# Splitting query and output weights on ScalarE instead of GpSimd, a new order of the middle, the last attention output in PSUM, and a shorter second layernorm

## The chip, the cores and the metric

The kernel runs on one Trainium2 chip, on all 8 cores of it at once. Each core has a matrix engine (TensorE, PE in the profile), a vector engine (VectorE, DVE), a scalar engine (ScalarE, ACT), a general engine (GpSimd, POOL) and a queue that issues transfers (SyncE, SP). PSUM is the memory of eight banks in which TensorE leaves its products; SBUF is the large on-chip memory. The time of a run is the device time, in microseconds (us), of the slowest of the 8 cores; lower is better.

## What is computed

A gated cross-attention block followed by a gated mixture-of-adapters layer, in fp32, on 4 batches of 256 tokens of width 512 that attend to 1601 context rows of width 512. The core of the reference:

```python
# 32 query heads of width 128 in 8 groups of 4; one key and one value head per group
q = (layernorm(x) @ Wq + bq).reshape(B, L, 8, 4, 128)
k, v = split(ctx @ Wkv + bkv)                  # (B, 1601, 8, 128) each
attn = softmax(einsum('blkgd,bmkd->bkglm', q, k) / sqrt(128))
o = einsum('bkglm,bmkd->blkgd', attn, v).reshape(B, L, 4096) @ Wo + bo
x = x + tanh(g_xattn) * o

h = layernorm(x)
top2 of softmax(h @ W_router.T), renormalised   # 8 experts
lora = sum over the two experts of weight * (h @ A_e.T) @ B_e.T * 2
x = x + tanh(g_ffn) * (h @ W_base.T + b_base + lora)
```

## The kernel before

Each core takes half of one batch: 128 tokens, with all 32 heads and all 1601 keys. Every product of the attention part is made from split operands: an fp32 matrix is cut into a high part (the value rounded to TensorE's reduced fp32 format, fp32r) and a low part (value minus high part), and a product is three matmuls into one bank, high with low, low with high and high with high (`product`, L1315 to L1317). So every operand, the weights among them, needs one instruction that forms the high part and one that subtracts.

The work runs in eight groups g = 0 to 7, one key/value head and four query heads in each. Of a group TensorE makes: `query(g)` (12 matmuls), four transposes of it, `keys(g, c)` in four chunks c of the context, `scores(g, kt)` for 13 tiles of 128 keys, `values(g, kt)` for the same tiles (3 matmuls each), and `project(g, h)` for four heads (3 each). `value_tile(pair, kt)` makes the value rows of two groups at once (12 matmuls of 256 columns for a tile). TensorE makes group g+1's scores while it makes group g's values.

The other engines stand around it. ScalarE copies score tiles from a ring of three PSUM banks to `scoresT` (`evict`, L543), takes exponentials (`exp`, L574), and forms the high parts of keys, values, queries, probabilities (`p_hi`, L590) and outputs. VectorE keeps the running maximum over score tiles (L858), subtracts it (L943), adds up the exponentials (L959), normalises, and forms low parts (`k_lo`, `q_lo`, `v_lo` L846, `o_lo`). GpSimd forms the low parts of the probabilities (`p_lo`, L412) and, in `split` (L388 high part, L391 low part), both parts of each group's weights: `split_wq`, `split_wk`, `split_wo`, and `split_wv` for a pair. `scores(g, kt)` waits until the running maximum has taken tile kt-3; `evict(g+1, kt)` waits for `p_lo(g, kt)` and the running sum of tile kt; tiles 2u and 2u+1 of `value_tile` are unit u, whose bank is free again once `v_lo` has read it.

No scheduler runs: the order on each engine is written out by hand. It is a prologue for group 0, a loop body for two groups (executed at g = 1, 3, 5 on ACT, DVE and POOL and g = 0, 2, 4 on PE), and an epilogue for groups 6 and 7. Engines meet only by semaphores.

At the end, group 7's output is normalised in two halves of 256 columns into the SBUF tile `q_nat` (`last_normalise`, L982), its high part is made by ScalarE (`last_o_hi`, L563) and its low part by VectorE (`last_o_lo`, L987), which then reads `q_nat` and the high part, both in SBUF. `project(7, h)` waits for the low parts and for the two halves of the split last output weight (`split_wo(7, i)` on GpSimd). `accumulate(7)` (L1002) adds the projection to the residual `acc`. Then the second layernorm: statistics of `acc` (L1268, L1269), variance plus epsilon (L1270), its power -0.5 on GpSimd (L493), the normalised `xn` (L1272), its transposes (L1615), and the router and adapter product (L1623). `keep_warm(n)` is n transposes of the identity into a bank nobody reads: 56 at the start, 34 while the second layernorm runs.

## Time and profile before

| what | value |
|---|---|
| time, median of 3 runs | 373.61 us (373.6 to 373.73) |
| the profiled execution, time | 373.23 us |
| its span on the slowest core (core 2) | 371.7 us |
| spans of the eight cores | 369.5 to 371.7 us |
| TensorE busy | 361.6 us, 97% |
| VectorE busy | 311.3 us, 84% |
| GpSimd busy | 271.4 us, 73% |
| ScalarE busy | 226.7 us, 61% |
| granted TensorE clock | 1.0 on all cores |

Times are read on core 2. A row of a timeline gives the start, the time taken, engine, line, operation, output and inputs, shape, count, and in brackets the idle time before it with what ended it. Matmuls overlap, so their distance from start to start, not their length, says how fast TensorE goes. Groups and their stretches, for orientation: group 0's scores begin at 31.98 us; two groups last 84.6 us after that; group 7's scores begin at 309.67 us, the projection of group 6 at 350.83 us, that of group 7 at 355.19 us, the transposes of the second layernorm at 362.00 us.

### The profile page before, as it was taken

Reading aid. Unit: us, or ns where it says so; the run is one execution under the profiler, and the core shown is the slowest. Engines: PE = TensorE matmul, PEld = TensorE weight load, DVE = VectorE, ACT = ScalarE, POOL = GpSimd, SP = SyncE. Lnnn points to the kernel's source line nnn. Section 1 sums busy time; section 2 is a strip of 40 time slices with the busy share of each in tenths; the row PEclk is TensorE's granted clock in tenths of the full one; section 3 lists DMA queues with packets and bytes.
Section 4 is the critical chain, followed back from the end, with each engine's and each line's share of the span. In section 5 each row is a group of like instructions: output and inputs, shape, how many; then the busy total and the mean of one; then the engine's idle time right before and its main releaser. Section 6 shows DMA issues by size and latency. Waiting matters only on the chain.

```text
span 371.7 us, 7317 instructions; the slowest of 8 cores (369.5 to 371.7 us)
## 1 busy us (share of the span) xinstructions
PE 361.6 (97%) x2007; PEld 309.0 (83%) x2007; DVE 311.3 (84%) x558; ACT 226.7 (61%) x385; POOL 271.4 (73%) x208
## 2 busy tenths in 40 slices
PE   7997999999999999999999999999999999999986
PEld 7996888878888988978887988987888987788774
DVE  1656889999999996779999996769999999989763
ACT  3565649754876394663877295672877288869300
POOL 3161707899898963789898972779898998869921
PEclk9999999999999999999999999999999999999999
DMA  7964131010330060010240060010150030008200
GB/s 171 302 184 182 30 113 31 2 58 0 112 145 3 0 226 31 1 57 2 82 175 0 3 223 33 1 26 34 45 212 2 2 113 3 1 2 236 78 2 29
DMA packets 7208, 27.38 MB, mean 74 GB/s; under 512 B 1152, under 2 KB 1920, under 8 KB 5120
## 3 DMA queue, kind: packets, MB, share of 16 engines
q1 hardware_dynamic: 7168, 26.92, 22.2%
q8 instruction: 17, 0.28, 0.3%
q14 instruction: 23, 0.19, 0.2%
HBM read 26.65 MB, written 0.26 MB: 72 GB/s over the span
## 4 chain that ended last, share of the span: by engine, by line
PE 84%; DMA 5%; DVE 4%; issue 3%; SPq 3%; ACT 1%; DVEq 0%; ACTq 0%
PE psum L1315 27%; PE psum L1316 27%; PE psum L1317 27%; DMA bo_rows<-in_bo 5%; PE psum L1364 2%; SPq L318 1%; DVE psum L959 1%; PE psum L1344 1%; DVE last_oT_lo L987 1%; ACT scoresT L543 0%; DVE running_max L858 0%; PE psum L1623 0%; ACT k_hi L513 0%; SPq L332 0%; DVE f_out L1307 0%
## 5 line engine op out<-in xcount | busy, mean ns | idle before, releaser
L412 POOL TENSOR_TENSOR pT_lo<-scoresT,pT_hi 128x512 fp32r<-128x512 f32 (+1 forms) x104 | 132.7, 1303 | 54.4 <-ACT pT_hi L590 54.1
L543 ACT ACTIVATE scoresT<-psum 128x512 f32<-128x512 f32 (+1 forms) x104 | 61.2, 596 | 24.6 <-PE psum L1317 16.3
L590 ACT ACTIVATE pT_hi<-scoresT 128x512 fp32r<-128x512 f32 (+1 forms) x104 | 62.4, 626 | 14.6 <-PE psum L1317 13.9
L574 ACT ACTIVATE scoresT<-scoresT 128x1024 f32<-128x1024 f32 (+1 forms) x64 | 55.7, 895 | 22.0 <-DVE scoresT L943 21.8
L858 DVE TENSOR_TENSOR running_max<-psum,running_max 128x512 f32<-128x512 f32 (+1 forms) x88 | 59.9, 681 | 7.7 <-ACT scoresT L543 5.9
L959 DVE TENSOR_TENSOR psum<-psum,scoresT 128x512 f32<-128x512 f32 x88 | 60.8, 691 | 2.5 <-DVE psum L959 0.5
L943 DVE TENSOR_TENSOR scoresT<-scoresT,psum 128x1024 f32<-128x1024 f32 (+1 forms) x64 | 62.1, 1010 | 0.6 <-PE psum L1364 0.3
L1315 PE MATMUL psum<-wv_hi,ctx_lo 128*128 128x256 f32 (+1 forms) x208 | 58.3, 280 | 0.0
L1317 PE MATMUL psum<-wv_hi,ctx_hi 128*128 128x256 f32 (+1 forms) x208 | 58.1, 280 | 0.0
L1316 PE MATMUL psum<-wv_lo,ctx_hi 128*128 128x256 f32 (+1 forms) x208 | 58.0, 279 | 0.0
L1315 PE MATMUL psum<-ctx_hi,wk_lo 128*128 128x512 f32 (+2 forms) x128 | 44.8, 350 | 0.0
L1316 PE MATMUL psum<-ctx_lo,wk_hi 128*128 128x512 f32 (+2 forms) x128 | 44.3, 346 | 0.0
L1317 PE MATMUL psum<-ctx_hi,wk_hi 128*128 128x512 f32 (+2 forms) x128 | 44.0, 344 | 0.0
L1315 PE MATMUL psum<-q_hi,k_lo 128*128 128x512 f32 (+1 forms) x104 | 41.3, 397 | 2.5 <-DVE q_lo L839 1.9
L1315 PE MATMUL psum<-pT_hi,v_lo 128*128 128x512 f32 (+1 forms) x104 | 41.7, 401 | 0.6 <-DVE v_lo L846 0.6
L1316 PE MATMUL psum<-q_lo,k_hi 128*128 128x512 f32 (+1 forms) x104 | 41.0, 395 | 0.0
L1316 PE MATMUL psum<-pT_lo,v_hi 128*128 128x512 f32 (+1 forms) x104 | 41.0, 394 | 0.0
L1317 PE MATMUL psum<-q_hi,k_hi 128*128 128x512 f32 (+1 forms) x104 | 41.0, 394 | 0.0
L1317 PE MATMUL psum<-pT_hi,v_hi 128*128 128x512 f32 (+1 forms) x104 | 40.8, 392 | 0.0
L1316 PEld LDWEIGHTS psum<-wv_lo,ctx_hi 128*128 128x128 f32 (+1 forms) x208 | 38.3, 184 | 1.6
L1315 PEld LDWEIGHTS psum<-wv_hi,ctx_lo 128*128 128x128 f32 (+1 forms) x208 | 38.2, 184 | 1.4
L1317 PEld LDWEIGHTS psum<-wv_hi,ctx_hi 128*128 128x128 f32 (+1 forms) x208 | 38.2, 184 | 0.0
(152 smaller groups left out, 712.3 us busy)
## 6 DMA issues: line engine op xcount, KB each, us to landing
wq_raw<-in_Wq SPq DMA_DIRECT2D x8, 1024.0 KB, 9.6
wo_raw<-in_Wo SPq DMA_DIRECT2D x7, 1024.0 KB, 6.4
wk_raw<-in_Wk SPq DMA_DIRECT2D x8, 256.0 KB, 2.9
wv_raw<-in_Wv SPq DMA_DIRECT2D x4, 512.0 KB, 3.7
ctx_raw<-in_ctxT SPq DMA_DIRECT2D x4, 512.0 KB, 11.4
last_wo_raw<-in_Wo SPq DMA_DIRECT2D x1, 1024.0 KB, 7.0
ctx_raw<-in_ctxT SPq DMA_DIRECT2D x2, 321.0 KB, 14.9
ctx_raw<-in_ctxT SPq DMA_DIRECT2D x2, 256.0 KB, 4.8
```

What stands on the lines that cost most here:

```text
L318: sp.dma_start(ctx_chunk(ctx_raw, c)[:, ks, 0:valid], part[:, ks, :]).then_inc(ctx_ld[c][i], 16)
L412: pool.tensor_tensor(lo[0:n, :], sT[0:n, kt, :], f32(hi[0:n, :]), ALU.subtract)\
L543: act.activation(sT[0:n, kt, :], bank(kt % S_RING)[0:n, :], ACT.Copy).then_inc(s_ev, 1)
L574: act.activation(part, part, ACT.Exp).then_inc(ex_s, 1)
L590: act.activation(p_slot(g, kt)[0][0:n, :], sT[0:n, kt, :], ACT.Copy).then_inc(p_hi_s, 1)
L858: dve.tensor_tensor(rmax[0:n, :], bank(kt % S_RING)[0:n, :], so_far, ALU.max).then_inc(mx_s, 1)
L943: dve.tensor_tensor(part, part, bank(B_M)[0:n, :].unsqueeze(1) .to_broadcast([n, len(STEPS[b]), QW]), ALU.subtract).then_inc(sub_s, 1)
L959: dve.tensor_tensor(sum_bank(g) if kt < KT - 1 else csum[:, :], sum_bank(g), sT[:, kt, :], ALU.add)\
L1315: nc.tensor.matmul(o, a[1], b[0], start=first, stop=False)
L1316: nc.tensor.matmul(o, a[0], b[1], start=False, stop=False)
L1317: ins = nc.tensor.matmul(o, a[0], b[0], start=False, stop=last)
L1364: ins = nc.tensor.transpose(o, source, ident[:, :])
```

## The change

1. **Weights.** `split_wq` and `split_wo` on GpSimd lose their first instruction. ScalarE gets `wq_hi`, `wo_hi` and `last_wo_hi`, which form the high parts of the query weights (groups 1 to 7) and of all output weights, two halves each; GpSimd waits for them and subtracts. `wk` and `wv` stay as they were.
2. **Order.** The hand-written lists of all four engines are new from group 0 to the end: the same operations, in other places.
3. **Start.** The 56 warm transposes become 32, then the first two quarters of `keys(0, 0)`, 12 more, the last two quarters, 8 more. `k_hi(0, 1)`, `q_hi(0)` and some low parts stand elsewhere.
4. **Last output.** `last_normalise` writes to two PSUM half banks (banks 3 and 0) instead of `q_nat`; `last_o_hi` and `last_o_lo` read them there, and VectorE takes the halves one after the other.
5. **Second layernorm.** The last accumulation also leaves its row sum (`accum_out`). One small instruction makes minus the mean, the next adds it to `acc`: `xn` is now only centred. The statistics follow behind, and 1/std is applied later: to the difference of the two best router values and, with the gate, in the last instruction (`tg_rstd`). 19 warm transposes stand where 34 were.

```diff
         def split_wq(g, i):
-
             if g < KVH:
-                split(wq_raw, wq, wq_ld, wq_hi_s, wq_split, 2 * (g - 1) + i, g, slice(2 * i, 2 * i + 2))
+                half = slice(2 * i, 2 * i + 2)
+                pool.wait_ge(wq_hi_s, 2 * (g - 1) + i + 1)
+                pool.tensor_tensor(wq[1][:, half, :], wq_raw[:, half, :], f32(wq[0][:, half, :]), ALU.subtract)\
+                    .then_inc(wq_split, 1)
...
+        def wq_hi(g, i):
+            if g < KVH:
+                half = slice(2 * i, 2 * i + 2)
+                act.wait_ge(wq_ld, 16 * (g + 1))
+                act.activation(wq[0][:, half, :], wq_raw[:, half, :], ACT.Copy).then_inc(wq_hi_s, 1)
+
+        def wo_hi(g, i):
+            half = slice(2 * i, 2 * i + 2)
+            act.wait_ge(wo_ld, 16 * (g + 1))
+            act.activation(wo[0][:, half, :], wo_raw[:, half, :], ACT.Copy).then_inc(wo_hi_s, 1)
+
+        def last_wo_hi(i):
+            half = slice(2 * i, 2 * i + 2)
+            act.wait_ge(last_wo_ld, 16)
+            act.activation(wo7[0][:, half, :], wo7_raw[:, half, :], ACT.Copy).then_inc(last_wo_hi_s, 1)
...
         def last_normalise(i):
...
-            dve.tensor_tensor(q_nat[:, half], pv_bank(KVH - 1)[:, half], rrow[:, half], ALU.mult).then_inc(on_s, 1)
+            dve.tensor_tensor(last_o_bank(i), pv_bank(KVH - 1)[:, half], rrow[:, half], ALU.mult).then_inc(on_s, 1)
...
-            dve.scalar_tensor_tensor(oT7[1][:, half], q_nat[:, half], bv[:, KVH - 1:KVH],
+            dve.scalar_tensor_tensor(oT7[1][:, half], last_o_bank(i), bv[:, KVH - 1:KVH],
                                      f32(oT7[0][:, half]), ALU.add, ALU.subtract).then_inc(o_split, 1)
...
+        def last_accumulate():
+            dve.wait_ge(o_mm, KVH)
+            dve.wait_ge(o_add, KVH - 1)
+            dve.scalar_tensor_tensor(acc[:, :], u_bank(KVH - 1), tg[:, 0:1], acc[:, :], ALU.mult, ALU.add,
+                                     accum_out=f_mean[:, 0:1]).then_inc(o_add, 1)
...
-        step(dve.bn_stats(stats[:, :], acc[:, :]))
-        step(dve.bn_aggr(mv[:, :], stats[:, :]))
-        dve.tensor_scalar(veps[:, :], mv[:, 1:2], EPS, None, ALU.add).then_inc(f_var, 1)
-        dve.wait_ge(f_rstd, 1)
-        dve.tensor_scalar(xn[:, :], acc[:, :], mv[:, 0:1], rstd[:, :], ALU.subtract, ALU.mult)\
-           .then_inc(f_xn_s, 1)
+        step(dve.tensor_scalar(f_mean[:, 1:2], f_mean[:, 0:1], -1.0 / DM, None, ALU.mult))
+        dve.tensor_scalar(xn[:, :], acc[:, :], f_mean[:, 1:2], None, ALU.add).then_inc(f_xn_s, 1)
+        dve.bn_stats(stats[:, :], acc[:, :]).then_inc(f_stat, 1)
         dve.wait_ge(f_tr, 2)
         dve.tensor_copy(f_xT[:, 2:4, :].rearrange("p k t -> p (k t)"), bank(3, 2 * P)).then_inc(f_xT2_s, 1)
-
+        dve.wait_ge(f_stat, 1)
+        dve.bn_aggr(mv[:, :], stats[:, :]).then_inc(f_stat, 1)
+        dve.wait_ge(f_stat, 2)
+        dve.tensor_scalar(veps[:, :], mv[:, 1:2], EPS, None, ALU.add).then_inc(f_var, 1)
 
         dve.wait_ge(f_ra, 1)
         step(dve.max(sm[:, 24:32], bank(1, EXPERTS)))
-        dve.tensor_tensor(sm[:, 0:1], sm[:, 25:26], sm[:, 24:25], ALU.subtract).then_inc(f_nm, 1)
+        dve.wait_ge(f_rstd, 1)
+        dve.tensor_scalar(sm[:, 0:1], sm[:, 25:26], sm[:, 24:25], rstd[:, :], ALU.subtract, ALU.mult).then_inc(f_nm, 1)
...
-        keep_warm(56)
-        keys(0, 0)
+        keep_warm(32)
+        for half in range(2):
+            for k in range(half * DC // 2, (half + 1) * DC // 2):
+                keys_part(0, 0, k)
+            keep_warm(12 - 4 * half)
...
-        keep_warm(34)
+        keep_warm(19)
```

Three places show how the order moves. The first is VectorE in the loop, while group g's sums are folded and group g+1's maxima run; L846 (before) and L891 (after) is `v_lo`, and its 65x256 form is unit 6, the last of a pair; L858 and L903 are the running maximum. Before:

```order
L858 TENSOR_TENSOR running_max<-psum,running_max 128x512
L879 TENSOR_REDUCE psum<-block_transposed 128x16
L858 TENSOR_TENSOR running_max<-psum,running_max 128x512
L884 COPY swapped_row<-psum 64x16
L885 COPY swapped_row<-psum 64x16
L887 TENSOR_TENSOR psum<-psum,swapped_row 128x16
L846 TENSOR_TENSOR v_lo<-psum,v_hi 128x512
L858 TENSOR_TENSOR running_max<-psum,running_max 128x512
L893 COPY swapped_row<-psum 32x16 x3
L894 COPY swapped_row<-psum 32x16
L896 TENSOR_TENSOR row_of_four<-psum,swapped_row 128x16
L846 TENSOR_TENSOR v_lo<-psum,v_hi 65x256
```

After:

```order
L891 TENSOR_TENSOR v_lo<-psum,v_hi 128x512 x2
L1004 TENSOR_TENSOR psum<-psum,scoresT 128x512
L903 TENSOR_TENSOR running_max<-psum,running_max 128x512
L988 TENSOR_TENSOR scoresT<-scoresT,psum 65x512
L1004 TENSOR_TENSOR psum<-psum,scoresT 128x512
L903 TENSOR_TENSOR running_max<-psum,running_max 128x512
L1004 TENSOR_TENSOR column_sum<-psum,scoresT 128x512
L920 STREAM_TRANSPOSE block_transposed<-column_sum 128x512
L903 TENSOR_TENSOR running_max<-psum,running_max 128x512
L924 TENSOR_REDUCE psum<-block_transposed 128x16
L891 TENSOR_TENSOR v_lo<-psum,v_hi 65x256
L903 TENSOR_TENSOR running_max<-psum,running_max 128x512 x2
```

Unit 5 moved ahead of three sums and unit 6 ahead of the fold's copies. The second place is ScalarE at the end of group 7; `last_wo_hi` is the high part of the last output weight. Before:

```order
L574 ACTIVATE scoresT<-scoresT 65x512
L590 ACTIVATE pT_hi_115<-scoresT 128x512
L590 ACTIVATE pT_hi_117<-scoresT 128x512
L590 ACTIVATE pT_hi_119<-scoresT 65x512
L569 ACTIVATE inverse_rows<-psum 128x512
L551 ACTIVATE oT_hi<-psum,biases 128x512
L557 ACTIVATE inverse_rows<-psum 128x256 x2
L563 ACTIVATE last_oT_hi<-q_nat,biases 128x256 x2
```

After:

```order
L585 ACTIVATE scoresT<-scoresT 65x512
L631 ACTIVATE last_wo_hi<-last_wo_raw 128x1024
L601 ACTIVATE pT_hi_117<-scoresT 128x512
L580 ACTIVATE inverse_rows<-psum 128x512
L601 ACTIVATE pT_hi_119<-scoresT 65x512
L562 ACTIVATE oT_hi<-psum,biases 128x512
L631 ACTIVATE last_wo_hi<-last_wo_raw 128x1024
L568 ACTIVATE inverse_rows<-psum 128x256 x2
L574 ACTIVATE last_oT_hi<-psum,biases 128x256 x2
```

The last weight's two halves stand between the probabilities of tiles 10 to 12 and the two inverses. The third place is VectorE from the last output to the transposes of the second layernorm. Before:

```order
L982 TENSOR_TENSOR q_nat<-psum,inverse_rows 128x256 x2
L987 SCALAR_TENSOR_TENSOR last_oT_lo<-q_nat,biases,last_oT_hi 128x256 x2
L992 TENSOR_SCALAR tanh_gate_b_base<-b_base_rows,tanh_gates 128x512
L1002 SCALAR_TENSOR_TENSOR acc<-psum,tanh_gates,acc 128x512 x2
L1268 BN_STATS stats<-acc 128x6
L1269 BN_AGGR mean_var<-stats 128x2
L1270 TENSOR_SCALAR var_eps<-mean_var 128x1
L1272 TENSOR_SCALAR xn<-acc,mean_var,rstd 128x512
```

After:

```order
L1032 SCALAR_TENSOR_TENSOR last_oT_lo<-psum,biases,last_oT_hi 128x256
L1037 TENSOR_SCALAR tanh_gate_b_base<-b_base_rows,tanh_gates 128x512
L1047 SCALAR_TENSOR_TENSOR acc<-psum,tanh_gates,acc 128x512
L1053 SCALAR_TENSOR_TENSOR acc,f_mean<-psum,tanh_gates,acc 128x512
L1325 TENSOR_SCALAR f_mean<-f_mean 128x1
L1326 TENSOR_SCALAR xn<-acc,f_mean 128x512
L1327 BN_STATS stats<-acc 128x6
L1329 COPY f_xT<-psum 128x256
L1331 BN_AGGR mean_var<-stats 128x2
```

The statistics moved from in front of `xn` to behind it.

## Rows read from the trace of the kernel before

**Rows 1.** The page, busy time of each engine (us, share of the span)
```profile
PE 361.6 (97%) x2007; PEld 309.0 (83%) x2007; DVE 311.3 (84%) x558; ACT 226.7 (61%) x385; POOL 271.4 (73%) x208
```

**Rows 2.** Waits of PE (us in total, times, longest us)
```profile
PE psum L1315 <- DVE q_lo L839: 1.9, 1, 1.9
...
PE psum L1315 <- DVE last_oT_lo L987: 1.3, 1, 1.3
PE psum L1315 <- DVE v_lo L846: 0.6, 3, 0.2
PE psum L1315 <- DVE running_max L858: 0.5, 2, 0.3
```

**Rows 3.** Start: VectorE's accumulator start, waiting for a transfer
```profile
30.11 0.75 DVE L1009 SCALAR_TENSOR_TENSOR acc<-bo_rows,tanh_gates,x_in 128x512 f32<-128x512 f32 x1 [1.99 <-DMA bo_rows<-in_bo]
```

**Rows 4.** Busy time in two groups, one stretch of 84.6 us
```profile
134.00:218.60 84.60, 84.41 (x466) 72.29 (x465) 74.04 (x138) 53.06 (x90) 67.68 (x49) 1.00 0.18 63
```

**Rows 5.** Groups of instructions by shape: busy us, mean ns
```profile
L391 POOL TENSOR_TENSOR wo_lo<-wo_raw,wo_hi 128x1024 fp32r<-128x1024 f32 x14 | 33.8, 2413 | 2.1
...
L388 POOL TENSOR_SCALAR wq_hi<-wq_raw 128x1024 fp32r<-128x1024 f32 x14 | 14.8, 1054 | 10.5 <-DMA wq_raw<-in_Wq 10.5
...
L504 ACT ACTIVATE ctx_hi<-ctx_raw 128x1024 fp32r<-128x1024 f32 x2 | 2.0, 1046 | 0.0
...
L826 DVE SCALAR_TENSOR_TENSOR k_lo<-psum,biases,k_hi 128x256 fp32r<-128x256 f32 x8 | 3.7, 457 | 0.0
```

**Rows 6.** Timelines, end of a pair: PE, then VectorE
```profile
166.58 0.39 PE L1317 MATMUL psum<-pT_hi,v_hi 128*128 128x512 f32 x1
167.16 0.47 PE L1315 MATMUL psum<-pT_hi,v_lo 65*128 65x512 f32 x1 [0.19 <-DVE v_lo L846]
...
166.49 0.42 DVE L846 TENSOR_TENSOR v_lo<-psum,v_hi 65x256 fp32r<-65x256 f32 x1
```

**Rows 7.** Timelines, group 7: PE, then GpSimd
```profile
316.08 0.47 PE L1315 MATMUL psum<-q_hi,k_lo 128*128 128x512 f32 x1 [0.26 <-DVE running_max L858]
...
331.12 16.43 POOL L412 TENSOR_TENSOR pT_lo<-scoresT,pT_hi 128x512 fp32r<-128x512 f32 x13 [3.69 <-ACT pT_hi L590]
```

**Rows 8.** Timelines, last output: VectorE, GpSimd, PE
```profile
352.50 2.83 DVE L987 SCALAR_TENSOR_TENSOR last_oT_lo<-q_nat,biases,last_oT_hi 128x256 fp32r<-128x256 f32 x2 [0.43 <-ACT last_oT_hi L563]
...
352.26 2.39 POOL L391 TENSOR_TENSOR last_wo_lo<-last_wo_raw,last_wo_hi 128x1024 fp32r<-128x1024 f32 x1
...
350.83 0.47 PE L1315 MATMUL psum<-wo_hi,oT_lo 128*128 128x512 f32 x1 [0.16 <-issue]
...
355.19 0.46 PE L1315 MATMUL psum<-last_wo_hi,last_oT_lo 128*128 128x512 f32 x1 [1.32 <-DVE last_oT_lo L987]
...
358.06 3.88 PE L1344 MATMUL psum<-ident 128*128 128x128 f32 x34
```

**Rows 9.** Timelines, second layernorm: VectorE, GpSimd, PE
```profile
358.39 0.75 DVE L1002 SCALAR_TENSOR_TENSOR acc<-psum,tanh_gates,acc 128x512 f32<-128x512 f32 x1 [2.01 <-PE psum L1317]
359.25 0.69 DVE L1268 BATCH_NORM_STATS2 stats<-acc 128x6 f32<-128x512 f32 x1
...
360.33 0.15 DVE L1270 TENSOR_SCALAR var_eps<-mean_var 128x1 f32<-128x1 f32 x1
361.31 0.55 DVE L1272 TENSOR_SCALAR xn<-acc,mean_var,rstd 128x512 f32<-128x512 f32 x1 [0.82 <-POOL rstd L493]
362.74 0.42 DVE L1275 COPY f_xT<-psum 128x256 f32<-128x256 f32 x1 [0.88 <-PE psum L1615]
364.31 0.17 DVE L1279 MAX8 f_small<-psum 128x8 f32<-128x8 f32 x1 [1.15 <-PE psum L1623]
...
360.63 0.57 POOL L493 TENSOR_TENSOR rstd<-var_eps,half_neg 128x1 f32<-128x1 f32 x1 [5.98 <-DVE var_eps L1270]
362.12 1.27 POOL L497 TENSOR_TENSOR f_x_bias<-acc,tanh_gate_b_base 128x512 f32<-128x512 f32 x1 [0.92 <-DVE xn L1272]
...
362.00 0.63 PE L1615 MATMUL psum<-ident,xn 128*128 128x128 f32 x4
```

More of the change, by code:

```diff
@@ L707, in _ @@
-                k_hi(g + 1, 3)
-                p_hi(g, 2)
-                evict(g + 1, 0)
-                for kt in range(3, 6):
+                for kt in range(2, 4):
+                    p_hi(g, kt)
+                exp(g, 3)
+                k_hi(g + 1, 3)
+                for kt in range(0, 2):
+                    evict(g + 1, kt)
+                exp(g, 4)
+                p_hi(g, 4)
+                evict(g + 1, 2)
+                exp(g, 5)
+                p_hi(g, 5)
+                exp(g, 6)
@@ L711, in _ @@
+                for kt in range(3, 5):
+                    evict(g + 1, kt)
+                wo_hi(g, 0)
+                for kt in range(6, 8):
                     p_hi(g, kt)
-                for kt in range(1, 4):
+                for kt in range(5, 8):
                     evict(g + 1, kt)
-                p_hi(g, 6)
-                for b in range(5, 7):
-                    exp(g, b)
-                v_hi((g + 1) // 2, 0)
-                for kt in range(4, 6):
-                    evict(g + 1, kt)
@@ L720, in _ @@
-                p_hi(g, 7)
-                exp(g, 7)
-                p_hi(g, 8)
-                for kt in range(6, 8):
-                    evict(g + 1, kt)
-                for kt in range(9, 11):
-                    p_hi(g, kt)
-                evict(g + 1, 8)
+                p_hi(g, 8)
+                exp(g, 7)
+                p_hi(g, 9)
+                evict(g + 1, 8)
+                p_hi(g, 10)
+                wo_hi(g, 1)
+                v_hi((g + 1) // 2, 0)
+                evict(g + 1, 9)
@@ L748, in _ @@
+                for kt in range(2, 4):
+                    p_hi(g + 1, kt)
                 k_hi(g + 2, 2)
@@ L1055, in _ @@
         x_lo()
-        k_lo(0, 0)
+        for c in range(0, 2):
+            k_lo(0, c)
         for i in range(0, 2):
             ctx_lo(2, i)
+        ctx_lo(3, 0)
         q_bias(0)
@@ L1061, in _ @@
         q_lo(0)
-        k_lo(0, 1)
-        for i in range(0, 2):
-            ctx_lo(3, i)
-        for kt in range(1, 4):
+        v_lo(0, 1)
+        ctx_lo(3, 1)
+        v_lo(0, 2)
+        k_lo(0, 2)
+        for kt in range(1, 8):
             running_max(0, kt)
-        k_lo(0, 2)
-        v_lo(0, 1)
-        running_max(0, 4)
         k_lo(0, 3)
-        for kt in range(5, 8):
-            running_max(0, kt)
-        v_lo(0, 2)
         for kt in range(8, 10):
@@ L1102, in _ @@
         running_max(1, 2)
-        for kt in range(5, 7):
+        for kt in range(5, 9):
             running_sum(0, kt)
         running_max(1, 3)
-        k_lo(1, 3)
-        for kt in range(7, 9):
-            running_sum(0, kt)
         for g in range(KVH - 2):
```

487 lines of the change are left out of this document (257 added, 230 removed).

## The prediction, made before the changed kernel ran

> **What bounds the kernel now.** I read the page's busy times first: TensorE is busy 97% of the span, the next engine, VectorE, 84%, GpSimd 73% and ScalarE 61% [rows 1]. So TensorE's stream of matmuls is the bound, and since the change leaves the number of its products as it is, it can bring only what TensorE now stands still, plus the tail behind the last projection, where TensorE has no products of its own to make. Then I read TensorE's waits [rows 2]: 1.9 us at the start, three of 0.2 us for `v_lo`, two for the running maximum, 1.3 us for the last output's low part. Between group 0's scores and the last projection these are 2.4 us of idle time. A wait costs more than its idle time: in [rows 6] the matmul behind a 0.19 us wait starts 0.58 us after the one before it, while matmuls of 512 columns otherwise start 0.23 to 0.24 us apart (the twelve of the last projection take 2.87 us from 355.19 to 358.06, [rows 8]). So each of the three costs 0.35 us.
>
> The busy shares also say what the change is not: GpSimd, which is relieved, is no bound over the middle. In the 84.6 us of two groups it is busy 67.7 us, ScalarE 53.1 us, VectorE 74.0 us, and TensorE 84.4 us [rows 4].
>
> The sum is made against the profiled execution: 373.23 us, span 371.7 us on core 2, 1.5 us around it; the median of the three runs, 373.61 us, lies 0.4 us above, and I carry the difference over to it.
>
> **The weights.** GpSimd loses 30 instructions, 14 each for query and output weights and 2 for the last, at 1.05 us [rows 5]: 31.6 us, of 271.4. ScalarE gains 30 of the same shape; its own copy of 128x1024 from SBUF took 1.05 us as well [rows 5], so 226.7 becomes about 258 us, 69% of the span. In a pair of groups that is 8 more, 8.4 us: 53.1 becomes 61.5 of 84.6 us, and GpSimd falls to about 59. The cover of the moved work is ScalarE's idle time, 31 us a pair before, 23 after. Queued behind each of these copies are evictions, exponentials and high parts, and a score tile evicted 1.05 us late holds the ring of three banks on which TensorE's scores wait. If the cover is gone, each such copy costs up to 1.05 us; if it is there, nothing. GpSimd's halves of a weight come 3.5 us each now (1.05 and 2.4, [rows 5]) and 2.4 then. Nobody waits for them now, so this brings nothing by itself. Value: 0; bounds -0.2 to +2.
>
> **The middle.** All orders are new, so I went through one pair of groups and the last group, with the durations of the rows, and put each wait of TensorE beside its producer. In the loop, `v_lo` of unit 6 now stands behind the fold's first reduction instead of behind its copies, some 2 us ahead of where TensorE's products of tile 12 need the shared engine's result, and TensorE makes value tile 12 earlier. The three waits go: 3 x 0.35 = 1.04 us. What is late next, by the same walk: the low part of the key chunk 1, since `keys(g, 3)` now follows `keys(g, 2)` at once (0.6 us to spare), and `values(g, 12)` of odd groups behind `p_lo` (0.1 to 0.2 us to spare), three times each. Value: -1.0; bounds -1.1 to +1 (each of the six places late by one 0.35 us restart is +2.1, and -1.1 + 2.1 = +1).
>
> **Group 7.** Two waits for the running maximum [rows 2, 7] go in my walk: value tiles 9, 10 and 11 stand between the last score tiles, so VectorE has 1.4 us more for each of three. Each costs 0.4 us with its restart (0.25 idle here, 0.19 above), and a third pause without a row lies between them: 1.1 us. It cannot be much more, for another chain is near: GpSimd's 13 low parts of group 7 run 16.43 us without a gap from 331.12 us [rows 7], up to 347.55. They would begin 0.6 us later, at 331.7: GpSimd's second half of `wo_lo` waits for ScalarE's `wo_hi(6, 1)`, which stands behind a value unit, and takes 2.4 us [rows 5]. So the last low part is ready at 348.15; three matmuls, the spread of the inverses and `o_lo` behind it take 1.7 us, and the projection of group 6 starts at 349.85 instead of 350.83 [rows 8]. Value: -1.0; bounds 0 (the chain slips by 1 us, as `inverse_rows` now stands ahead of `p_hi(7, 12)`) to -1.1.
>
> **The last output.** First the rows: two instructions of 128x256 took 2.83 us together, and the first was in work from 352.50 to 354.94, just until GpSimd's subtraction of the last weight (352.26 to 354.65) had ended; `k_lo` of the same size, which reads PSUM and one SBUF tile, takes 0.46 us [rows 5, 8]. GpSimd was at such subtractions beside it all through the kernel, so reading PSUM is what frees it. The Trainium skill, SBUF — State Buffer, "Who interferes with whom", has the rule: a VectorE instruction with two SBUF inputs and a GpSimd instruction that reads SBUF exclude each other for a whole instruction, and one with at most one SBUF input does not contend; by that rule, the trace agrees. With both halves at 0.46 us, and normalise, high part and low part of half 0 done about 2.1 us after the inverses' matmuls, the low part is ready at 352.0, before TensorE ends group 6's projection: 12 matmuls at 0.23, 349.85 + 2.8 = 352.65. Half 1 is ready at 353.4 and needed at 354.05; the last weight's low halves at 350.5 and 352.9. So projection 7 starts 2.8 us after projection 6, not 4.36 [rows 8]: -1.56, and its first matmul without a restart -0.07. Value: -1.6; bounds -1.6 to 0 (none of it, if something else keeps the half late).
>
> **The second layernorm.** Now 3.61 us pass from the start of the last accumulation to the transposes (358.39 to 362.00, [rows 9]). After it: accumulation 0.75, a handoff 0.1 (359.15 to 359.25 now), the small scaling 0.15 (the 128x1 row), 0.1, `xn` 0.55, and 0.14 to TensorE: 1.8 us. The statistics 0.69, their two small steps and GpSimd's 0.57 leave the path. `accum_out` is in no row; between nothing and one more small instruction, 0.15; I take 0, as it writes one value a row. TensorE's 19 warm transposes end 2.07 us after the projection (0.109 each: 34 of them fill 3.88 us now, the length of the last one included, [rows 8]) and the transposes are wanted at 2.1: no wait. The clock was granted 1.0 here and no row shows it fall. Value: -1.8; bounds -1.8 to -1.6.
>
> Behind the transposes, VectorE makes statistics, copy, aggregate and variance, GpSimd the power: counted from the transposes the copy ends at 1.16 (0.74 + 0.42), variance at 1.5, the power at 2.25; the best two router values are there at 2.48 (2.31 + 0.17), as now. So 1/std is 0.2 us early: 0. `tg_rstd` is hidden behind the expert transposes.
>
> **The start.** Core 2 waits at its first scores for `q_lo`, behind `gated_residual`, which waits for a transfer until 30.11 us [rows 3]. No transfer is moved, and the warm transposes only fill: 0 on this core; other cores may gain 0.3 us and are not the slowest. Value 0; bounds -0.4 to +0.3.
>
> **Sum.** -1.0 - 1.0 - 1.6 - 1.8 = -5.4 us: 373.2 becomes 367.8, and 373.6 becomes **368.2 us**.
>
> **The rivals.**
> - *A collision on the small steps* (chance 0.14). GpSimd's `f_x_bias`, 1.27 us, ran from 362.12, when VectorE had only `xn` behind it and a PSUM copy [rows 9]. It now follows the power: from 2.26 to 3.53 us after the transposes, over the router's small SBUF instructions, of which the difference of the best two (at 2.6) is on the path. Blocked until 3.55, it gives 0.95 us back: 369.2 us. For it: the 2.44 us above is this very case. Against: the new instruction has one tensor input of one element a row; no row has such a one beside GpSimd. The same section of the Trainium skill counts `tensor_scalar` among the instructions that can take both ports, and the collision would follow by it if it does at one element; no run here shows that yet.
> - *New waits in the middle* (0.22). ScalarE, 16% fuller in a pair, or the 0.1 to 0.6 us margins above turn out short. Three to six restarts of 0.35 us: +1.0 to +2.1, so 369.2 to 370.3 us. Against: my walk found none; for: all its margins are thinner than a handoff or two.
> - *The half buys nothing* (0.05): the last output still waits, 369.8 us.
> - *ScalarE becomes the late engine* (0.04), the slower end. Two wide copies stand before `o_hi` and exponentials in the loop, two before a group's last evictions. If every group's last eviction slips so far that the maximum, the exponentials and then the values come late, each of the seven group turns costs up to 1.05 us: +7.4 - 5.4 = +2.0, 375.6 us. It outweighs the gain from 0.8 us a turn. Against: by the walk the maximum is found 0.5 us earlier than now, not later.
> - *The order gains nothing and half of the tail is eaten* (0.04): within 0.2% of now, 373 us.
>
> **How the numbers follow.** The forecast, 368.2 us with its own range 367.2 to 369.0, has 0.51. The range of 8 in 10 reaches over the collision and the new waits: 367.2 to 370.6 us; outside are the two last rivals and a little on the low side. A measurement of this kernel can tell about 0.2%, 0.75 us, from no change. Faster by more: 0.92; within: 0.04; slower: 0.04.
>
> **What would show it.** In the changed profile: TensorE's waits without `v_lo` and without the last output's low part; ScalarE near 258 us, GpSimd near 240; the low part of the last output 0.46 us twice; 1.8 us from the last accumulation to the transposes; the difference of the router values about 0.28 us behind the maximum (not 1.2, the collision); the start at 31.98 us unchanged on a core that waits for `bo_rows`. New lines of 0.2 us each for `p_lo`, `k_lo` or the running maximum among TensorE's waits would make the second rival right, and idle time of TensorE that evictions end would make the fourth.

## The result, and the profile after

The changed kernel takes **367.81 us** (median of 4 runs, 367.27 to 368.42), the kernel before, run beside it, 373.67 us (4 runs, 373.60 to 374.02). The ratio is 0.9842, with a 95% interval of 0.9821 to 0.9863. The forecast was 368.2 us, in a range of 367.2 to 370.6. The profiled execution took 367.27 us, its span 365.7 us on core 6, where before had 371.7 us on core 2. Every core was granted the full clock in both. (Some later runs had one die at a lower clock; every ratio below leaves such runs out, but a median or a highest time may contain them.)

Busy times of the page, the answer to [rows 1]; then TensorE's waits (us in total, times, longest us), the answer to [rows 2]:

```profile
PE 357.9 (98%) x1988; PEld 307.0 (84%) x1988; DVE 309.9 (85%) x561; ACT 254.0 (69%) x415; POOL 240.1 (66%) x178
```

```profile
PE psum L1404 <- POOL ident L382: 1.9, 1, 1.9
PE psum L1375 <- POOL wq_lo L431: 1.5, 2, 1.3
PE psum L1682 <- ACT f_xT L850: 0.4, 1, 0.4
PE psum L1424 <- DVE column_sum L1004: 0.3, 1, 0.3
PE psum L1424 <- DVE row_max L977: 0.3, 1, 0.3
PE psum L1424 <- DVE running_max L903: 0.2, 1, 0.2
```

`v_lo`, the last output and the first `q_lo` are gone from the list. At the start stands a new wait, for the low part of group 0's query weight; in group 7 its transposes (L1424) wait newly for the column sum and for the running maximum. Busy time in the same stretch of two groups as in [rows 4], with the same columns:

```profile
134.00:218.60 84.60, 84.60 (x470) 73.09 (x469) 74.75 (x139) 61.05 (x100) 60.02 (x41) 1.00 0.21 67
```

ScalarE has 8.0 us more and GpSimd 7.7 us less (the walk had 8.4), and TensorE is busy in every microsecond of it.

**Where the 6.0 us went.** The starts of six matmuls divide the span of a core into seven stages: the first scores; the query products of group 7; the scores of group 7; the projections of groups 6 and 7; the warm transposes; the end. For each kernel this is its slowest core; each figure is the difference of two starts of the PE timeline, and the column before the span is the time from the first warm transpose to the last instruction, taken before the span is rounded.

| kernel | first scores at | to query 7 | to scores 7 | to projection 6 | to projection 7 | to warm transposes | to the end | span |
|---|---|---|---|---|---|---|---|---|
| before | 31.98 | 267.48 | 10.21 | 41.16 | 4.35 | 2.87 | 13.64 | 371.7 |
| **changed** | 31.72 | 265.76 | 10.21 | 40.57 | 2.88 | 2.77 | 11.84 | 365.7 |
| b_psum | 31.84 | 267.59 | 10.17 | 41.18 | 2.87 | 2.77 | 13.65 | 370.1 |
| b_ln | 31.48 | 267.42 | 10.21 | 41.19 | 4.30 | 2.85 | 11.83 | 369.3 |
| b_tail | 31.85 | 267.50 | 10.17 | 41.17 | 2.88 | 2.77 | 11.82 | 368.2 |
| b_mid_act | 32.33 | 268.70 | 10.22 | 42.01 | 4.29 | 2.85 | 13.66 | 374.1 |
| a_mid_pool | 29.57 | 276.38 | 13.90 | 40.58 | 2.87 | 2.78 | 11.83 | 377.9 |
| a_wo_pool | 31.38 | 267.68 | 11.05 | 40.50 | 2.88 | 2.82 | 11.83 | 368.1 |
| a_last_pool | 31.63 | 265.81 | 10.19 | 40.58 | 2.86 | 4.27 | 11.97 | 367.3 |
| a_vlo6_late | 32.85 | 268.02 | 10.21 | 40.58 | 2.88 | 2.78 | 11.86 | 369.2 |
| a_qnat | 31.25 | 265.83 | 10.19 | 40.58 | 3.64 | 3.05 | 11.91 | 366.4 |
| a_best | 30.59 | 265.77 | 10.21 | 40.77 | 2.88 | 2.77 | 12.02 | 365.0 |
| a_head | 30.68 | 265.74 | 10.22 | 40.58 | 2.88 | 2.78 | 11.88 | 364.8 |
| a_again (= changed) | 31.85 | 265.83 | 10.23 | 40.57 | 2.87 | 2.77 | 11.84 | 366.0 |

So the change gives -0.26 at the start, -1.72 in the loop, -0.59 in group 7, -1.47 and -0.10 around the last projection, and -1.8 behind it. Where the granted clock stays at 1.00, the short stages repeat to 0.1 us and the loop to 0.2 us from core to core and from run to run (the loop of b_mid_act, with 0.9, is the exception); the first column does not, and it is what makes medians scatter. This table, more than the ratios, separates causes of one microsecond.

**The last output**, VectorE and GpSimd, the answer to [rows 8]:

```profile
350.01 0.48 DVE L1032 SCALAR_TENSOR_TENSOR last_oT_lo<-psum,biases,last_oT_hi 128x256 fp32r<-128x256 f32 x1 [0.73 <-ACT last_oT_hi L574]
...
351.56 0.48 DVE L1032 SCALAR_TENSOR_TENSOR last_oT_lo<-psum,biases,last_oT_hi 128x256 fp32r<-128x256 f32 x1 [0.72 <-ACT last_oT_hi L574]
```

```profile
346.67 4.75 POOL L450 TENSOR_TENSOR last_wo_lo<-last_wo_raw,last_wo_hi 128x1024 fp32r<-128x1024 f32 x2
```

The first low part runs in the middle of GpSimd's subtraction (346.67 to 351.42) and takes 0.48 us.

**The second layernorm**, VectorE, GpSimd and PE, the answer to [rows 9]:

```profile
354.24 0.75 DVE L1053 SCALAR_TENSOR_TENSOR acc<-psum,tanh_gates,acc 128x512 f32<-128x512 f32 x1 [1.14 <-PE psum L1377]
354.92 0.08 DVE L1053 DVE_READ_ACCUMULATOR acc<-psum,tanh_gates,acc 128x1 f32 x1
355.11 0.15 DVE L1325 TENSOR_SCALAR f_mean<-f_mean 128x1 f32<-128x1 f32 x1
355.37 0.49 DVE L1326 TENSOR_SCALAR xn<-acc,f_mean 128x512 f32<-128x512 f32 x1
...
358.31 0.17 DVE L1336 MAX8 f_small<-psum 128x8 f32<-128x8 f32 x1 [0.80 <-PE psum L1682]
358.66 0.27 DVE L1338 TENSOR_SCALAR f_small<-f_small,rstd 128x1 f32<-128x1 f32 x1 [0.18 <-DVE f_small L1336]
```

```profile
357.65 0.56 POOL L504 TENSOR_TENSOR rstd<-var_eps,half_neg 128x1 f32<-128x1 f32 x1 [6.23 <-DVE var_eps L1333]
358.18 1.26 POOL L508 TENSOR_TENSOR f_x_bias<-acc,tanh_gate_b_base 128x512 f32<-128x512 f32 x1
```

```profile
356.00 0.63 PE L1674 MATMUL psum<-ident,xn 128*128 128x128 f32 x4
```

From the start of the last accumulation to the transposes it is 1.76 us (354.24 to 356.00), where it was 3.61. The row sum costs a row of its own, the accumulator's read of 0.08 us. The difference of the router's two values ran from 358.66 to 358.93, inside GpSimd's `f_x_bias` (358.18 to 359.44).

### The profile page after: what moved, and what is told of

Same layout as the page of the kernel before. It is cut to its first block, busy times and chain, and to the rows that moved or that the text cites. A ratio compares the mean times of both kernels' runs of the same rounds, so it can differ in the third digit from the quotient of the medians.

```text
span 365.7 us, 7284 instructions; the slowest of 8 cores (364.3 to 365.7 us)
## 1 busy us (share of the span) xinstructions
PE 357.9 (98%) x1988; PEld 307.0 (84%) x1988; DVE 309.9 (85%) x561; ACT 254.0 (69%) x415; POOL 240.1 (66%) x178
## 4 chain that ended last, share of the span: by engine, by line
PE 87%; DVE 4%; issue 3%; DMA 2%; ACT 1%; POOL 1%; SPq 1%; DVEq 0%; ACTq 0%; POOLq 0%
PE psum L1375 28%; PE psum L1376 28%; PE psum L1377 28%; DMA ctx_raw<-in_ctxT 2%; PE psum L1424 2%; DVE psum L1004 2%; POOL wq_lo L431 1%; PE psum L1404 1%; ACT wq_hi L610 0%; PE psum L1682 0%; DVE scoresT L988 0%; ACT scoresT L585 0%; DVE f_out L1367 0%; PE psum L1689 0%; SPq L324 0%
## 5 line engine op out<-in xcount | busy, mean ns | idle before, releaser
L585 ACT ACTIVATE scoresT<-scoresT 128x1024 f32<-128x1024 f32 (+1 forms) x64 | 57.3, 900 | 16.5 <-DVE scoresT L988 16.5
L903 DVE TENSOR_TENSOR running_max<-psum,running_max 128x512 f32<-128x512 f32 (+1 forms) x88 | 59.8, 680 | 8.5 <-ACT scoresT L554 7.2
L438 POOL TENSOR_TENSOR wq_lo<-wq_raw,wq_hi 128x1024 fp32r<-128x1024 f32 x14 | 33.5, 2406 | 14.8 <-ACT wq_hi L621 14.8
```

The costliest lines, as they stand in the source:

```text
L438: pool.tensor_tensor(wq[1][:, half, :], wq_raw[:, half, :], f32(wq[0][:, half, :]), ALU.subtract)\
L585: act.activation(part, part, ACT.Exp).then_inc(ex_s, 1)
L903: dve.tensor_tensor(rmax[0:n, :], bank(kt % S_RING)[0:n, :], so_far, ALU.max).then_inc(mx_s, 1)
```

## The experiments

Names with b_ are edits of the kernel before, names with a_ are edits of the changed kernel. Each chip ran the kernel before beside them: 372.72 us beside b_psum, b_ln, a_mid_pool and a_last_pool, 373.53 beside b_tail, b_mid_act, a_vlo6_late and a_best, 372.66 beside a_wo_pool, a_qnat, a_head and a_again.

### The parts of the tail, each alone

**b_psum**: the kernel before with the last output in PSUM.

```diff
-            dve.tensor_tensor(q_nat[:, half], pv_bank(KVH - 1)[:, half], rrow[:, half], ALU.mult)
+            dve.tensor_tensor(last_o_bank(i), pv_bank(KVH - 1)[:, half], rrow[:, half], ALU.mult)
...
-        for k in range(0, 2):
-            last_normalise(k)
-        for k in range(0, 2):
-            last_o_lo(k)
+        last_normalise(0)
+        last_o_lo(0)
+        last_normalise(1)
+        last_o_lo(1)
```

> The kernel before with the last output in PSUM half banks and its halves taken one after the other, and nothing else. Theory (the low part in SBUF is shut out by GpSimd's subtraction of the last weight): the two low parts take 0.46 us each instead of 2.83 together, the projection of group 7 starts 2.8 to 2.9 us after that of group 6 instead of 4.36: -1.5 us, 372.1 to 372.2. Rival (something else keeps the half late, or a PSUM bank costs as much): 373.5 to 373.7.

Measured: 371.55 us, ratio 0.9956 (0.9935 to 0.9976). In the table only the two columns around projection 7 differ from before, by -1.48 and -0.10.

**b_ln**: the kernel before with the mean from the accumulation.

```diff
-        step(dve.bn_stats(stats[:, :], acc[:, :]))
-        step(dve.bn_aggr(mv[:, :], stats[:, :]))
+        step(dve.tensor_scalar(f_mean[:, 1:2], f_mean[:, 0:1], -1.0 / DM, None, ALU.mult))
+        dve.tensor_scalar(xn[:, :], acc[:, :], f_mean[:, 1:2], None, ALU.add).then_inc(f_xn_s, 1)
...
-        keep_warm(34)
+        keep_warm(19)
```

> The kernel before with the second layernorm of the changed kernel (row sum from the accumulation, centred xn, statistics behind it, 19 warm transposes) and nothing else. Theory: 2.1 us instead of 3.94 from the last projection's end to the transposes, and nothing given back behind them: -1.8 us, 371.8. Rival (GpSimd's sum of residual and bias blocks the router's small steps): -0.9 us, 372.8.

Measured: 370.83 and 370.72 us in its two undisturbed runs, too few for an interval. Only the last stage differs, 11.83 for 13.64 us.

**b_tail**: the kernel before with both edits, b_psum and b_ln.

> The kernel before with the two changes of the tail alone (last output in PSUM halves, mean from the accumulation). If they add, as the prediction has them: -1.6 and -1.8, so -3.4 us, a ratio of 0.991. Rival, they share a cause (the same standing still, counted twice): about -2 us, 0.995. The rest of the change's 5.9 us, about 2.5, would then be owed to the new order of the middle and of group 7.

Measured: 370.11 us, ratio 0.9928 (0.9894 to 0.9962). By the table the two stages are those of b_psum and b_ln, -1.57 and -1.8: they add, and the rival of a shared cause falls. What is left of the 6.0 us belongs to the loop and to group 7.

### The last output back in SBUF

**a_qnat**: the changed kernel, the halves in `q_nat` again, in the new order.

```diff
-            dve.tensor_tensor(last_o_bank(i), pv_bank(KVH - 1)[:, half], rrow[:, half], ALU.mult)
+            dve.tensor_tensor(q_nat[:, half], pv_bank(KVH - 1)[:, half], rrow[:, half], ALU.mult)
```

> The changed kernel with the last output's halves back in SBUF (q_nat); the order normalise, low part, normalise, low part stays. If VectorE's low part (two SBUF inputs) and GpSimd's subtraction of the last weight shut each other out, last_o_lo of half 0 starts at 350.01 us as now and ends only after GpSimd's second subtraction, at 351.42 + 0.4, so TensorE's last projection waits 0.8 to 0.9 us, and half 1 another 0.2: +1.1 us, ratio to the changed kernel 1.003. If PSUM is only a faster source: the low part takes some 0.1 us more, and within 0.3 us of the changed kernel.

Measured: 368.43 us, ratio 0.9904 (0.9874 to 0.9934), beside 0.9893 for the changed kernel on that chip; the times can't tell them apart, the stages can: +0.76 and +0.28, so +1.04 us. The timelines of VectorE and GpSimd:

```profile
349.60 1.63 DVE L1032 SCALAR_TENSOR_TENSOR last_oT_lo<-q_nat,biases,last_oT_hi 128x256 fp32r<-128x256 f32 x1 [0.76 <-ACT last_oT_hi L574]
351.15 0.41 DVE L1027 TENSOR_TENSOR q_nat<-psum,inverse_rows 128x256 f32<-128x256 f32 x1
352.33 0.48 DVE L1032 SCALAR_TENSOR_TENSOR last_oT_lo<-q_nat,biases,last_oT_hi 128x256 fp32r<-128x256 f32 x1 [0.76 <-ACT last_oT_hi L574]
```

```profile
346.20 4.75 POOL L450 TENSOR_TENSOR last_wo_lo<-last_wo_raw,last_wo_hi 128x1024 fp32r<-128x1024 f32 x2
```

The first half takes 1.63 us and ends 0.3 us behind GpSimd's subtraction (350.95); the second, with GpSimd idle, takes 0.48 us from the same SBUF tile. So SBUF is no slower a source: the two engines shut each other out. By the Trainium skill, SBUF — State Buffer, "Who interferes with whom", a VectorE instruction with two SBUF inputs and one of GpSimd that reads SBUF do so for a whole instruction, and the trace agrees.

### The high parts back on GpSimd

**a_mid_pool**: in the changed kernel, the high parts of the query weights of groups 1 to 7 and of the output weights of groups 0 to 6 go back to GpSimd, each just ahead of its low part.

```diff
-                pool.wait_ge(wq_hi_s, 2 * (g - 1) + i + 1)
-                pool.tensor_tensor(wq[1][:, half, :], wq_raw[:, half, :], f32(wq[0][:, half, :]), ALU.subtract)
+                split(wq_raw, wq, wq_ld, wq_hi_s, wq_split, 2 * (g - 1) + i, g, slice(2 * i, 2 * i + 2))
```

> The changed kernel with the high parts of the query weights (groups 1 to 7) and of the output weights of groups 0 to 6 back on GpSimd, at the place of their low parts; the last output weight stays on ScalarE. Theory of the prediction (nobody waits for these weights, so moving them is worth nothing by itself): within 0.5 us of the changed kernel, 367.5 to 368.3. Rival (the new order lives on GpSimd's relief: low parts of the probabilities come late): 369 us or more, with TensorE waiting for p_lo or for the weights.

Measured: **379.81 us**, ratio 1.0191 (1.0163 to 1.0220): 12 us slower than the changed kernel (13 by the two ratios), and slower than the kernel before. This was the miss that taught most. TensorE's waits, first row, and the timeline of GpSimd behind the scores of an odd group:

```profile
PE psum L1365 <- POOL wq_lo L397: 8.2, 6, 1.8
```

```profile
117.51 1.05 POOL L394 TENSOR_SCALAR wo_hi<-wo_raw 128x1024 fp32r<-128x1024 f32 x1
118.71 2.40 POOL L397 TENSOR_TENSOR wo_lo<-wo_raw,wo_hi 128x1024 fp32r<-128x1024 f32 x1
...
128.20 1.05 POOL L394 TENSOR_SCALAR wq_hi<-wq_raw 128x1024 fp32r<-128x1024 f32 x1
129.40 2.37 POOL L397 TENSOR_TENSOR wq_lo<-wq_raw,wq_hi 128x1024 fp32r<-128x1024 f32 x1
```

The new order puts all four halves, `wo` and then the next `wq`, behind group g's 13 low parts in one block, right ahead of the products that read them. In the changed kernel the block takes 9.5 us, and the halves of `wq_lo` are ready 2.6 and 1.6 us before TensorE wants them; with the high parts in it, it takes 14.3 us, and TensorE waits 0.92 and 1.79 us:

```profile
128.49 0.47 PE L1365 MATMUL psum<-wq_hi,xT_lo 128*128 128x512 f32 x1 [0.92 <-POOL wq_lo L397]
...
131.91 0.47 PE L1365 MATMUL psum<-wq_hi,xT_lo 128*128 128x512 f32 x1 [1.79 <-POOL wq_lo L397]
```

On the cores that kept the full clock (core 2: 273.29 and 12.34 us for the two columns, +9.7) a pair costs 3.2 us. On core 1 it costs 4.8 (+14.3), since there the granted clock fell as well, as the stretches of its PE show (us, busy, clock, DMA share, GB/s):

```profile
126.00:133.00 7.00, 4.28 (x17) 0.98 0.43 150
133.00:137.00 4.00, 4.00 (x20) 0.62 0.39 102
137.00:141.00 4.00, 4.00 (x19) 1.00 0.46 162
```

```profile
132.45 0.45 PE L1367 MATMUL psum<-wq_hi,xT_hi 128*128 128x512 f32 x1
132.70 0.63 PE L1365 MATMUL psum<-wq_hi,xT_lo 128*128 128x512 f32 x1
133.13 0.63 PE L1366 MATMUL psum<-wq_lo,xT_hi 128*128 128x512 f32 x1
```

Behind a stretch in which TensorE was busy 4.28 of 7 us, matmuls of 512 columns start 0.43 us apart instead of 0.23: 1.2 GHz for some 3 us, then 2.4 GHz again.

What this run shows is the price of the new order with the high parts in this one place. The kernel before has three halves, not four, in the block ahead of the query products (118.71 to 129.48 us), and TensorE, which starts them at 130.17 us, waits for none. An order of GpSimd that keeps the high parts and puts one half of `wo` behind `wq` was not tried, and might have cost less.

**a_wo_pool**: half the dose: in the changed kernel the output weights' high parts of groups 0 to 6 alone go back to GpSimd.

> The changed kernel with only the output weights' high parts (groups 0 to 6, 14 copies) back on GpSimd; the query weights' stay with ScalarE. This is half the dose of the run that gave both back and cost 12 us. In the changed kernel GpSimd's low parts of the query weight end 2.6 us (first half) and 1.6 us (second half) before TensorE wants them, in each odd group (126.95 and 129.32 us against 129.54 and 130.95). If the cost is these margins being overrun, two copies of 1.05 us ahead of them use 2.1 us: the first half is in time, the second 0.5 us late, three times: +1.7 us with the restarts, about 369.5 us, ratio to the kernel before 0.9888, granted clock 1.0. If the cost were spread over all copies (contention for SBUF), half of 12 us: 374 us, 1.0005. If a short wait of TensorE is enough to lower its clock to 0.96 of full speed in a stretch, as in that run, +5 us: 372.7.

Measured: 369.77 us, ratio 0.9926 (0.9901 to 0.9951). TensorE's waits:

```profile
PE psum L1371 <- POOL wq_lo L438: 1.8, 3, 0.6
```

Three waits of 0.6 us, one an odd group, clock 1.00; the stages are +1.9 and +0.84, so 0.9 us for each, 2.8 in all. The mechanism of the margins holds: half the copies cost 2.8 us, where all cost 9.7 to 14.3; each wait was 0.1 us longer than worked out and cost 0.3 us above its idle time. The rival of a cost spread evenly over all copies falls (it would be half of 9.7 to 14.3 us), and so does the rival in which waits this short lower the clock.

**a_last_pool**: the changed kernel with only the last weight's high parts back on GpSimd.

> The changed kernel with only the last output weight's high part back on GpSimd. GpSimd ends its last low part of a probability at 346.7 us and would need 7.1 us more for the weight instead of 4.75, so the second half would be there at about 353.9 while TensorE wants it at 352.5: +1.4 us, 369.2. Rival, as the prediction had it (the weights' move brings nothing by itself): no change, 367.8.

Measured: 367.80 us, ratio 0.9862 (0.9832 to 0.9891). The interval overlaps the changed kernel's, so the times do not show the +1.4 us expected. The stage does, on all eight cores: TensorE waits inside the last projection, which takes 4.23 to 4.29 us instead of 2.77. On this core:

```profile
353.88 0.47 PE L1371 MATMUL psum<-last_wo_hi,last_oT_lo 128*128 128x512 f32 x1 [1.26 <-POOL last_wo_lo L397]
```

**b_mid_act**: the other way round, the kernel before with the 28 copies on ScalarE, which I placed into its gaps, every other order left alone but for one half of `wo_lo`.

```diff
+                wq_hi(g + 1, 1)
+                for i in range(0, 2):
+                    wo_hi(g - 1, i)
                 o_hi(g - 1)
```

> The kernel before, in which ScalarE instead of GpSimd forms the high parts of the query weights of groups 1 to 7 and of the output weights of groups 0 to 6 (28 copies of 128x1024); every other order stays, but for GpSimd's first half of the output weight of group 6, which moves four low parts later. The prediction's step (the relief of GpSimd brings nothing by itself, nobody waits for the weights in the kernel before): within 0.6 us of the kernel before, TensorE's waits for v_lo, running maximum and the last output's low part as they were. Rival, by the run in which the changed kernel gave these copies back to GpSimd and became 12 us slower: the relief is worth something in any order, 2 us or more faster. Second rival: ScalarE's copies displace evictions in an order not laid out for them, 1 us or more slower, with new waits of TensorE that evictions or the running maximum end.

Measured: 375.21 us, ratio **1.0047** (1.0013 to 1.0081). Waits of TensorE:

```profile
PE psum L1346 <- DVE running_max L889: 0.9, 4, 0.3
PE psum L1346 <- DVE v_lo L877: 0.8, 3, 0.3
```

The three waits for `v_lo` stay, two more for the running maximum come, and group 7 takes 0.85 us longer: there a copy of `wo_hi` starts 5.29 us behind the group's first scores, so the next eviction starts 6.76 us behind them where it was 5.82, and VectorE stands still 0.95 us before the running maximum that needs it. Moving the work brings nothing in the old order and costs 0.4 to 1.3 us in the loop, by core. A better placing might have cost less; a gain could only come from waits for GpSimd's weights, and the old order has none.

### The place of v_lo

**a_vlo6_late**: the changed kernel with `v_lo` of unit 6 behind the sum of quarters again, ahead of the inverse.

```diff
                 sum_quadrant(g - 1)
-                v_lo((g + 1) // 2 - 1, 6)
...
                 sum_quarters(g - 1)
+                v_lo((g + 1) // 2 - 1, 6)
                 inverse(g - 1)
```

> The changed kernel with one VectorE instruction put back in each pair of groups: v_lo of unit 6 behind the fold's copies and the sum of quarters (before the shared engine's result), instead of behind the fold's first reduction. If the three waits for v_lo of the kernel before came from this place, and the margin in the trace is as read (values of tile 12 start at 165.2 us; the quarters end at 165.3, then 0.42 for the instruction and 0.1 to 0.2 to TensorE), each of three pairs waits 0.7 to 0.8 us: three waits for v_lo, +2.4 us, ratio to the changed kernel 1.0065. Rival, the waits went because TensorE's own order changed and not this place: no wait, within 0.4 us of the changed kernel.

Measured: 370.50 us, ratio 0.9923 (0.9888 to 0.9957); the loop takes 268.02 us instead of 265.76, **+2.26**. VectorE, then PE:

```profile
167.16 0.42 DVE L891 TENSOR_TENSOR v_lo<-psum,v_hi 65x256 fp32r<-65x256 f32 x1
```

```profile
167.84 0.47 PE L1375 MATMUL psum<-pT_hi,v_lo 65*128 65x512 f32 x1 [0.53 <-DVE v_lo L891]
```

Three waits of 0.53 us cost 0.75 us each: the idle time and 0.22 us more. The place of this one instruction makes the waits, as the walk had it.

### Group 7 and the start

**a_best**: `v_lo` and `v_hi` of the last unit behind the first two probabilities of group 7, to close a gap of 0.43 us in GpSimd's chain; and the first query weight's low parts on VectorE. Two more things move at the start: `gated_residual`, which waits for `bo_rows`, goes behind `k_lo(0, 2)`, and ScalarE's `tanh_gates` behind `q_hi(0)`; ScalarE's list in group 7 changes with VectorE's.

```diff
         x_normalised()
+        wq0_lo(0)
+        wq0_lo(1)
         x_lo()
+        wq0_lo(2)
+        wq0_lo(3)
...
-        v_lo((g + 1) // 2, 6)
         subtract_max(g + 1, 3)
+        v_lo((g + 1) // 2, 6)
```

> The changed kernel with two small changes meant to improve it. First, at the start the low parts of the first query weight move from GpSimd to VectorE, two before the low part of x and two behind it, the gated residual behind the next low key part, and the gates' tanh behind q_hi on ScalarE: if the first scores are late because GpSimd's subtraction and VectorE's shut each other out (2.24 us instead of 1.30 for one of them on core 6 of the changed kernel), the first scores start at 29.8 us on all cores instead of 30.3 to 31.7, -0.5 to -1.9 us. Second, in group 7 VectorE's and ScalarE's last value unit stand behind the first two probabilities: the 0.43 us pause in GpSimd's chain of low parts goes, -0.4 us. Together about 366.3 us, ratio 0.9805 to the kernel before. Rival: something else holds the start (the transfer of the query weight, which lands late), then nothing there, 367.4 us, 0.9833.

Measured: 366.54 us, ratio 0.9821 (0.9792 to 0.9851). GpSimd's low parts in group 7:

```profile
328.86 15.15 POOL L418 TENSOR_TENSOR pT_lo<-scoresT,pT_hi 128x512 fp32r<-128x512 f32 x12 [0.24 <-ACT pT_hi L599]
344.31 1.26 POOL L418 TENSOR_TENSOR pT_lo<-scoresT,pT_hi 65x512 fp32r<-65x512 f32 x1 [0.30 <-ACT pT_hi L599]
```

The gap of 0.43 us is gone, another of 0.30 us stands ahead of the last low part, for `p_hi(7, 12)`, and GpSimd ends its 13 low parts 39.0 us behind the group's scores, as in the changed kernel (346.71 there). Group 7 is 0.20 us *longer* (40.77). Its column sum starts 37.23 us behind the scores instead of 37.03, and TensorE waits 0.35 us for it instead of 0.26, and 0.20 us newly for group 6's inverse. In neither kernel does TensorE wait in group 7 for a low part of GpSimd: what it waits for there are VectorE's maxima, sums and inverse.

**a_head**: the start of a_best alone. **a_again**: the changed kernel itself, on the same chip.

> The changed kernel with the start's part of the last run alone (the first query weight's low parts on VectorE), without its change in group 7, which had cost 0.2 us there instead of bringing 0.4. The first scores start at 29.8 to 30.7 us as in that run, group 7 takes 40.57 us: slowest core 0.9 us earlier than the changed kernel, 0.2 us better than that run, about 366.4 us. Rival: what was gained in that run was a chip's or a core's luck, and the first scores scatter from 30 to 32 us again: 367.4.

> The changed kernel itself, on the same chip as the three others: 0.9842 of the kernel before, and the start of the first scores between 30 and 32 us by core, another core being the slowest than in its first profile, if the start is an accident of which of two instructions comes first.

Measured: 366.23 us, ratio 0.9842 (0.9822 to 0.9863) for a_head; 367.61 us, 0.9893 (0.9846 to 0.9940) for a_again. The profiles show what differs. In a_again core 0 has a span of 363.4 us and core 6 of 366.0 us. The first query weight's low parts on GpSimd, core 0 and then core 6, and VectorE on core 6:

```profile
18.04 5.05 POOL L431 TENSOR_TENSOR wq_lo<-wq_raw,wq_hi 128x512 fp32r<-128x512 f32 x4 [1.72 <-ACT wq_hi L610]
```

```profile
20.13 6.04 POOL L431 TENSOR_TENSOR wq_lo<-wq_raw,wq_hi 128x512 fp32r<-128x512 f32 x4 [3.23 <-ACT wq_hi L610]
```

```profile
23.81 4.18 DVE L863 TENSOR_TENSOR ctx_lo<-ctx_raw,ctx_hi 128x1024 fp32r<-128x1024 f32 x3 [0.20 <-ACT ctx_hi L515]
```

On core 6 the weight came 2.1 us later, so the last of the four fell on VectorE's context subtraction, and one shut the other out for 1.0 us; its first scores start at 31.85 us, core 0's at 29.23, so most of the 2.6 us between them is the late weight itself. With the start of a_head all cores start between 29.80 and 30.68, also core 4, where the weight came late too (its first high part starts at 19.21 us, and at 19.35 on core 6 of a_again). The twelve profiled kernels without this start, the kernel before among them, had their slowest first scores at 31.2 to 32.9 us, the two with the new one both at 30.7. Spans of a_head are 363.9 to 364.8 us. So a_head ends 1.2 us earlier than a_again in the profiles, 1.4 in the medians; the two intervals overlap a little, and I call it the better version, likely and not proven. Which of its edits does it is open: it moves the four low parts off GpSimd, and it also takes the wait for `bo_rows`, on which the slowest core of the kernel before stood, out of the way of `q_lo`.

## Why the prediction was right, and where not

**The bound** (TensorE's stream; only its standing still and the tail can be won) held: with the change TensorE is without a pause in the loop, and every large difference in the table is a wait of TensorE, a lower clock of it (a_mid_pool), or lies ahead of the first scores or behind its last product. The total, 5.9 us for 5.4, is closer than its terms: the middle brought 0.7 us more than forecast and group 7 0.4 us less, and that these two partly cancel is luck.

**The weights, value 0.** The term held in the sum: no wait in the loop, GpSimd at 240.1 as forecast, ScalarE at 254.0 (forecast 258; its 30 copies take 31.3 us, other ScalarE work 4 less, which I did not pursue). The sentence "Nobody waits for them now, so this brings nothing by itself" holds for the order before (b_mid_act) and fails for the new one: there the order rests on the relief: without it, and with the high parts just ahead of their low parts, it costs 9.7 us at full clock and 12 us in the time of the slowest core (a_mid_pool). I had costed the edits one by one against the old order; they are one edit. My expectation for a_mid_pool, within 0.5 us, failed for that reason.

**The middle, -1.0.** It was -1.7. The three waits went, and their cause is shown (a_vlo6_late). The term was mis-sized. A wait costs its idle time plus 0.22 us (0.53 cost 0.75), so 0.19 and 0.22 make 0.41, not 0.35: 1.2 us. The rest, 0.5, lies in a delay of 0.2 us before group 3's first scores and in pitches too small for a row; it was not tried apart. None of the six thin margins broke.

**Group 7, -1.0.** It was -0.6. The pauses of the walk went; by the distances of starts they had been worth 1.3 us. What failed is that nothing was put against them but "another chain is near: GpSimd's 13 low parts". That chain ended no wait of TensorE. New waits came at VectorE's results instead, 0.24 us for the running maximum at the transposes and 0.26 us for the column sum where it had been 0.03, and with smaller delays they took about 0.7 us back; moving work to close GpSimd's gap made the second longer (a_best).

**The last output, -1.6.** -1.57 in the trace of the change and -1.58 in b_psum, for two halves of 0.48 us (forecast 0.46). The cause, the two engines shutting each other out, is shown by a_qnat.

**The second layernorm, -1.8.** 1.76 us from the accumulation to the transposes where 1.8 were forecast, so -1.85; the stage from the warm transposes to the end gives -1.80, and -1.81 alone in b_ln. `accum_out` was taken at 0 and costs 0.08 us.

**The start, 0.** -0.26 between the slowest cores, which is luck: in a_again it was -0.13. What failed is the step behind it, that the slowest core stays one that waits for `bo_rows`: after the change it was one whose query weight came late (its first high part starts at 19.25 us on core 6, at 17.33 to 18.66 on the others) and on which GpSimd and VectorE then collide over its low part; the slowest core that waits for `bo_rows` starts at 31.31 us. The prediction used this very rule at the end of the kernel and didn't look for it at the start.

**The rivals.** The collision on the small steps fell: `f_small` started 0.35 us behind the maximum, not 1.2. New waits in the middle fell; those that came stand in group 7. The half bought its 1.6 us, and the order gained, so the third and the last rival fell too. ScalarE as the late engine did not come in the changed kernel, but b_mid_act shows it in small: in an order not laid out for them, the copies cost 0.5%.

## What to carry to other kernels

Moving work from one engine to another and laying out the orders anew are one edit: ask what the new order needs of the relieved engine, in margins of microseconds at the place where its work is read, and not only what the old order made wait. Price the bound engine's waits with the idle time and 0.2 to 0.3 us for each, and look for two-SBUF-input instructions of VectorE beside GpSimd in every stage, the start too. Where medians scatter by more than the effect, cut the span at a few matmuls: most stages repeat to 0.1 us.
